# Gates of the last layer's cells for two node tiles at a time on half the rows of the array, and adjacency tiles fetched in pairs in the first sweep

## The diff under test

In sweep 5 the node tiles' states and node inputs are laid out so that tile t sits on partitions 0 to 63 and tile t + 4 on 64 to 127. Per node tile the gates were two matmuls over all 128 rows (192 and 448 columns). Now they are an edge matmul over 128 rows (192 columns), a state matmul over 64 rows (384 columns) and a node matmul over 64 rows (192 columns); two tiles on different rows and in different PSUM banks are issued in turn. The four pairs of a cell are issued behind fp32 products 1, 2 and 3 of the visit and behind its sign product 1; they were issued all at once behind the four fp32 products. The copy of the transposed inputs out of PSUM goes from ScalarE to VectorE, in two halves. In sweep 1 two tiles that find two neighbouring slots come in one transfer of 2 MB, 16 KB in a row per partition (`adj_t` is laid out in pairs, and the other sweeps read their 8 KB out of them); the accumulator's slot moves from 13 to 18.

```diff
-            def rest_gates(g, into):
-                nc.tensor.matmul(into[:, D:8 * D], ET[:, g, :], w_rest,
-                                 start=False, stop=True, skip_group_check=True).then_inc(gates_made, 1)
+            def half_rows(g):
+
+                h, t = divmod(g, G // 2)
+                return slice(h * D, h * D + D), t
+
+            def state_gates(g, into):
+
+                rows, t = half_rows(g)
+                return nc.tensor.matmul(into.rearrange("p (n c) -> p n c", n=2)[:, :, D:4 * D], ET[rows, 1, t, :], w_state[rows, :],
+                                        start=False, stop=False, skip_group_check=True)
+
+            def node_gates(g, into):
+
+                rows, t = half_rows(g)
+                return nc.tensor.matmul(into[:, 4 * D:7 * D], ET[rows, 0, t, :], w_node[rows, :],
+                                        start=False, stop=True, skip_group_check=True)
...
-            def cell_gates(u):
-                p, g0, g1 = CELLS[u]
-                pe.wait_ge(et_copied, u + 1)
-                pe.wait_ge(late_loaded, 16 * LATE_LOADS)
-                for g in range(g0, g1):
-                    if g >= g0 + 2:
-                        pe.wait_ge(gates_read, gates_before(u) + g - g0 - 1)
-                    edge_gates(u, g, gate_bank(u, g))
-                    rest_gates(g, gate_bank(u, g))
+            def gates_of_two(u, k):
+
+
+                mine = GATE_ORDER[u][2 * k:2 * k + 2]
+                if k == 0:
+                    pe.wait_ge(et_copied, 2 * u + 2)
+                    pe.wait_ge(late_loaded, 16 * LATE_LOADS)
+                else:
+                    pe.wait_ge(gates_read, gates_before(u) + 2 * k)
+                for n, g in enumerate(mine):
+                    edge_gates(u, g, gate_bank(u, n))
+                for n, g in enumerate(mine):
+                    state_gates(g, gate_bank(u, n))
+                for n, g in enumerate(mine):
+                    node_gates(g, gate_bank(u, n)).then_inc(gates_made, 1)
...
                         for q in range(Q):
                             last_product(vis, p, q, first)
-                        for u, at in enumerate(CELL_AT):
-                            if done == at + 1:
-                                cell_gates(u)
+                            for u in gates_of:
+                                if q:
+                                    gates_of_two(u, q - 1)
...
                         for q in range(Q):
                             last_sign_product(vis, p, q, first)
+                            for u in gates_of:
+                                if q == 1:
+                                    gates_of_two(u, Q - 1)
...
-            cell_gates(LAST_BUT_ONE)
+            gates_of_two(LAST_BUT_ONE, 0)
+            gates_of_two(LAST_BUT_ONE, 1)
...
-            def cell_turned(u):
-                p, g0, g1 = CELLS[u]
-                if u == LAST_BUT_ONE:
-                    g1 = G
-                act.wait_ge(et_made, u + 1)
-                nc.scalar.copy(ET[:, g0:g1, :].rearrange("p g c -> p (g c)"), mid[:, g0 * P:g1 * P])\
-                    .then_inc(et_copied, 1)
...
+            def keep_inputs(u):
+
+                p, g0, g1 = CELLS[u]
+                wait(et_made, u + 1)
+                for half in (slice(0, HALF), slice(HALF, SB)):
+                    step(V.tensor_copy, ET_all[:, half], mid[:, half]).then_inc(et_copied, 1)
+
             def read_gates(u):
                 p, g0, g1 = CELLS[u]
-                for g in range(g0, g1):
-                    wait(gates_made, gates_before(u) + g - g0 + 1)
+                for k, g in enumerate(GATE_ORDER[u]):
+                    wait(gates_made, gates_before(u) + k + 1)
                     tt(gates[:, g, :, :].rearrange("p n c -> p (n c)"),
-                       gate_bank(u, g), bias, ALU.add).then_inc(gates_read, 1)
+                       gate_bank(u, k), bias, ALU.add).then_inc(gates_read, 1)
...
+                two = [s for s in may if s % 2 == 0 and s + 1 in may and v.sweep == 1 and q % 2 == 0 and t
+                       and max(free_from[s], free_from[s + 1]) <= max(t - PAIR_AHEAD, -1) and until[t + 1] <= limit.get(s + 1, until[t + 1])]
...
+                    if t in TOGETHER:
+                        free(t + 1)
+                        sp.dma_start(ring[:, s:s + 2, :, :].rearrange("p s k i -> p (s k i)"), adj[at // 2])\
                             .then_inc(loaded[s], 16)
```

More of the change, by code:

```diff
@@ L33 @@
 SLOTS = 19
-ACC_SLOT = 13
+ACC_SLOT = 18
 LATE_SLOT = 14
@@ L39 @@
 KEPT_FROM = 4
+PAIR_AHEAD = 5
 Visit = namedtuple("Visit", "n sweep row col kind layer half")
@@ L56 @@
 LAST_CELL = len(CELLS) - 1
+GATE_ORDER = [[g for t in range(G // 2) for g in (t, t + G // 2) if g0 <= g < g1] for _, g0, g1 in CELLS]
 CELL_AT = [5, 9, 13, 17, 21, 25, 29]
@@ L175, in number_tiles @@
     slot, fill, pe_no, act_no, sign_no, dve_no, fix_no, scan_no = {}, {}, {}, {}, {}, {}, {}, {}
+    signal, together = {}, set()
     row_tiles = ROWS * Q
@@ L188, in number_tiles @@
         if v.n == FIRST_OF[2]:
-            free_from = {s: at for s, at in free_from.items() if s < ACC_SLOT or s > PT_SLOT + 1}
+            free_from = {s: at for s, at in free_from.items() if s < LATE_SLOT or s > PT_SLOT + 1}
             free_from[ACC_SLOT] = v.n * Q
@@ L201, in number_tiles @@
                      LATE_SLOT: ROWS * row_tiles, LATE_SLOT + 1: ROWS * row_tiles}
-            s = min((s for s, at in free_from.items() if at <= t and until[t] <= limit.get(s, until[t])),
-                    key=lambda s: (free_from[s], s))
+            if t - 1 in together:
+                s = slot[t - 1] + 1
+                signal[t], fill[t] = signal[t - 1], fill[t - 1]
+            else:
+                may = [s for s, at in free_from.items() if at <= t and until[t] <= limit.get(s, until[t])]
+                two = [s for s in may if s % 2 == 0 and s + 1 in may and v.sweep == 1 and q % 2 == 0 and t
+                       and max(free_from[s], free_from[s + 1]) <= max(t - PAIR_AHEAD, -1) and until[t + 1] <= limit.get(s + 1, until[t + 1])]
+                if two:
+                    together.add(t)
+                s = min(two, key=lambda s: (max(free_from[s], free_from[s + 1]), s)) if two \
+                    else min(may, key=lambda s: (free_from[s], s))
+                fills[s] += 1 if v.half is None else KK
+                signal[t], fill[t] = s, fills[s]
             slot[t] = s
             free_from[s] = until[t]
-            fills[s] += 1 if v.half is None else KK
-            fill[t] = fills[s]
             if v.sweep == 1:
@@ L232, in number_tiles @@
     assert len(scan_no) == ROWS * ROWS * Q
-    return slot, fill, pe_no, act_no, sign_no, dve_no, fix_no, scan_no
-SLOT, FILL, PE_NO, ACT_NO, SIGN_NO, DVE_NO, FIX_NO, SCAN_NO = number_tiles()
+    return slot, signal, together, fill, pe_no, act_no, sign_no, dve_no, fix_no, scan_no
+SLOT, SIGNAL, TOGETHER, FILL, PE_NO, ACT_NO, SIGN_NO, DVE_NO, FIX_NO, SCAN_NO = number_tiles()
 def last_tile(n):
@@ L288, in build @@
         acc = ring[:, ACC_SLOT, :, :]
-        EH = ring[:, 5, 0, :].rearrange("p (g c) -> p g c", g=G)
-        ET = ring[:, 5, 1, :].rearrange("p (g c) -> p g c", g=G)
+        EH = ring[:, 5, 0, :].rearrange("p (t n h c) -> p n h t c", t=G // 2, n=2, h=2)
+        EH_blocks = ring[:, 5, 0, :].rearrange("p (b c) -> p b c", b=G)
+        ET = ring[:, 5, 1, :].rearrange("p (t n i) -> p n t i", t=G // 2, n=2)
+        ET_all = ring[:, 5, 1, :]
         gates = ring[:, 6:8, :, :].rearrange("p s k i -> p (s k i)").rearrange("p (g n c) -> p g n c", g=G, n=2)
@@ L301, in build @@
         bias = later[:, HALF:HALF + 8 * D]
-        w_rest = later[:, 16 * D:23 * D]
+        w_state = later[:, 16 * D:22 * D]
         w_edge = later[:, 23 * D:26 * D]
@@ L333, in build @@
         turn_by = {2: both0[:, :], 3: ident[:, :], 4: both2[:, :], 5: both_g[:, :]}
+        w_node = sb("w_node", [P, 3 * D])
         wgt_sb = sb("wgt_sb", [D, D])
@@ L467, in tiles, with adj_tile @@
             return slice(row * G, row * G + G)
+        def adj_tile(n):
+            return adj[n // 2][:, n % 2 * KK * SB:n % 2 * KK * SB + KK * SB].rearrange("p (k i) -> p k i", k=KK)
         def a_rows(sweep):
@@ L497, in _, with free @@
             held = {}
+            def free(t):
+                s = SLOT[t]
+                if s in held:
+                    before = held[s]
+                    if before in PE_NO:
+                        wait(pe_used, "pe", PE_NO[before])
+                    if before in ACT_NO:
+                        wait(act_seen, "act", ACT_NO[before])
+                    if before in DVE_NO:
+                        wait(dve_added, "dve", DVE_NO[before])
+                elif s == ACC_SLOT:
+                    wait(folded, "folded", ROWS)
+                held[s] = t
             def load(vis):
@@ L501, in load @@
                     t = vis.n * Q + q
+                    if t - 1 in TOGETHER:
```

(96 more changed lines are left out.)

## The program it belongs to

```python
def gru_cell(x, h, w_ih, w_hh, b_ih, b_hh):
    gi = x @ w_ih.T + b_ih
    gh = h @ w_hh.T + b_hh
    ir, iz, inn = split(gi, 3); hr, hz, hn = split(gh, 3)
    r = sigmoid(ir + hr); z = sigmoid(iz + hz)
    n = tanh(inn + r * hn)
    return (1 - z) * n + z * h
...
x = layernorm(x + L0(x, adj))          # degrees: needs all of adj first
x = layernorm(x + 1 - 0.1 * x - 0.01 * sum(x * (adj @ x)))
x = layernorm(x + L2(x, adj))
# L3: edge cell from the counts of positive and negative neighbours' features (128 wide),
#     node cell from the attention's output (64 wide), both with state h = x (64 wide)
edge_output = gru_cell(node_support, h, ...)
node_output = gru_cell(edge_support, h, ...)
x = layernorm(x + d_edge * edge_output + d_node * node_output)
```

## Where the time went without the edit

| | |
|---|---|
| time, median of 3 runs | 2541.79 us (2539.16 to 2543.83) |
| the profiled execution | 2538.84 us, its span 2537.1 us |
| TensorE busy | 2315.4 us (91%) |
| ScalarE busy | 1578.8 us (62%) |
| VectorE busy | 1089.3 us (43%) |
| adjacency transfers | 784 of 1024 KB, 64 of 512 KB; 340 GB/s mean over the span |
| chain that ended last | TensorE 75%, DMA 12%, VectorE 8%, ScalarE 2% |

### One profiled run, no edit

How to read it: one execution, slowest core, us unless ns; L and a number is a source line. 1 busy time by engine, 2 the same in 40 slices (tenths; PEclk the granted TensorE clock), 3 DMA queues, 4 the chain that set the end, 5 groups by cost and what they waited for, 6 DMA issues and landing times.

```text
span 2537.1 us, 24466 instructions
## 1 busy us (share of the span) xinstructions
PE 2315.4 (91%) x8798; PEld 929.6 (37%) x8798; DVE 1089.3 (43%) x1289; ACT 1578.8 (62%) x1200; POOL 238.4 (9%) x253
## 2 busy tenths in 40 slices
PE   2456687899999999999999999999999999999997
PEld 0111122222344443344444434444444434444443
DVE  7899999899631102221111032211201034355454
ACT  7777777777665573966774704444534466656665
POOL 1132123223100000000000031000000020000000
PEclk9967888899999999999999999999999999999999
DMA  9999999999999899999898789776676597887884
GB/s 400 420 421 421 421 420 418 413 417 421 405 421 377 308 364 365 421 421 380 331 331 318 258 348 381 276 254 233 234 258 236 191 344 308 303 311 286 308 303 152
DMA packets 140687, 862.34 MB, mean 340 GB/s; under 512 B 22432, under 2 KB 22592, under 8 KB 40208
## 3 DMA queue, kind: packets, MB, share of 16 engines
q1 hardware_dynamic: 139792, 859.89, 87.3%
q0 software_dynamic: 768, 0.82, 0.1%
HBM read 858.55 MB, written 2.10 MB: 339 GB/s over the span
## 4 chain that ended last, share of the span: by engine, by line
PE 75%; DMA 12%; DVE 8%; ACT 2%; issue 1%; SPq 0%; DVEq 0%; POOL 0%; ACTq 0%; POOLq 0%
PE odd L710 21%; PE even L710 20%; DMA ring<-in_adj_t 12%; PE even L688 8%; DVE ring L1330 7%; PE tail L688 6%; PE mid L688 5%; PE tail L738 4%; PE even L697 2%; ACT signs L1118 2%; PE mid L950 2%; PE odd L738 2%; PE odd L719 1%; PE mid L731 1%; PE mid L946 1%
## 5 line engine op out<-in xcount | busy, mean ns | idle before, releaser
L1118 ACT ACTIVATE signs<-ring 128x2048 fp8e4<-128x2048 f32 x512 | 958.7, 1904 | 363.8 <-PE tail L738 161.9
L1330 DVE TENSOR_TENSOR ring<-ring 128x2048 f32<-128x2048 f32 (+3 forms) x317 | 622.3, 1963 | 50.3 <-DMA ring<-in_adj_t 26.5
L710 PE MATMUL odd<-ring,X 128*128 128x512 f32 x1216 | 526.4, 593 | 0.0
L1129 ACT ACTIVATE signs<-ring 128x2048 f16<-128x2048 f32 x256 | 488.7, 1909 | 19.5 <-issue 1.1
L710 PE MATMUL even<-ring,X 128*128 128x512 f32 x1152 | 498.8, 593 | 0.0
L688 PE MATMUL even<-ring,X 128*64 128x512 f32 x1472 | 351.8, 620 | 0.1
L710 PEld LDWEIGHTS odd<-ring,X 128*128 128x128 f32 x1216 | 230.3, 190 | 286.7 <-issue 284.7
L710 PEld LDWEIGHTS even<-ring,X 128*128 128x128 f32 x1152 | 218.0, 190 | 271.4 <-issue 269.9
L719 PE MATMUL odd<-signs,ones 128*32 128x512 fp8e4 x1024 | 123.2, 479 | 183.2 <-ACT signs L1118 182.8
L1330 DVE TENSOR_TENSOR ring<-odd,ring 64x512 f32<-64x512 f32 (+1 forms) x11 | 7.0, 639 | 500.0 <-PE odd L710 499.8
L688 PE MATMUL mid<-ring,X 128*64 128x512 f32 x896 | 216.0, 617 | 5.2 <-DMA ring<-in_adj_t 2.1
(11 more groups left out here) (183 smaller groups left out, 1237.7 us busy)
## 6 DMA issues: line engine op xcount, KB each, us to landing
ring<-in_adj_t SPq DMA_DIRECT2D x784, 1024.0 KB, 9.3
ring<-in_adj_t SPq DMA_DIRECT2D x64, 512.0 KB, 6.7
x_stage<-in_x SPq DMA_DIRECT2D x8, 256.0 KB, 12.1
out_y<-X SPq DMA_DIRECT2D x7, 256.0 KB, 8.4
out_y<-X SPq DMA_DIRECT2D x2, 128.0 KB, 2.0
x_stage<-in_bhhe POOLq DMA_DIRECT2D x1, 96.0 KB, 6.7
x_stage<-in_bhhn POOLq DMA_DIRECT2D x1, 96.0 KB, 8.4
ring<-in_bihe POOLq DMA_DIRECT2D x1, 64.0 KB, 6.2
```

The lines of the kernel that those rows point to most:

```text
L710: last = nc.tensor.matmul(into[:, h * HALF:h * HALF + HALF], X[:, k_tile + kk, :], src[:, kk, h * HALF:h * HALF + HALF], start=first and k ...
L1118: nc.scalar.activation(signs[:, (SIGN_NO[t] - 1) % SIGN_SLOTS, :, :], ring[:, SLOT[t], :, :], ACT.Sign, saturate=False)\
L1129: nc.scalar.activation(scanned[:, n % 2, :, :], ring[:, SLOT[t], :, :], ACT.Relu, scale=-1.0, accum_out=neg_seen[:, n:n + 1]).then_inc(act ...
L1330: return do(*operands, **options)
```

## Timing with the edit

Run time went up by 0.71%.

The changed kernel takes 2560.52 us (median of four runs, 2554.82 to 2561.49), the kernel before in the same comparison 2541.72 us: a ratio of 1.0071, 95% interval 1.0059 to 1.0083. It is slower by 18.8 us. The forecast was 2548 us, slower, with a range from 2531 to 2560; the median lies half a microsecond above the upper end of that range.

The account below looks back on a forecast made before the run. A sweep 5 cell was held bound by a loop through four engines, so the last gate's end counts. Seven cells +9 us, sweep 1 -3, last cell +0.5: 2548 us expected, range 2531 to 2560, slower at 0.53.

Parts of the forecast that it names:

- The step on the last gate's place: Sweep 5, per cell: gates save 0.4 to 1.6 us, two sign products before last pair cost 0.9 to 1.04 each.
- The second read: Sweep 5, behind each cell's last pair of gates: two reads come instead of one, 0.7 us more.
- The copy: Sweep 5: the copy that leaves ScalarE is not on the loop that bounds a cell; no cost given.
- The tail: End of the kernel: the last cell, serial at its end, adds about 0.5 us.
- The gain in sweep 1: Sweep 1: longer rows in a transfer can give little, -3 us, as DMA runs full and VectorE is busy.
- The rival in the prediction: Sweep 5: full row overlap and loop slack save 2.2 us per cell, transfers several more: 2522 us; faster had 0.27.

## Looking back

### Why the prediction had the direction and missed the size

**The main cause.** The change makes the cells' gates cheaper for TensorE (2.02 us for two tiles in place of 2 x 1.08) and puts the last of them later, and later is what counts. Behind the last gate stands a chain that is set by other engines: VectorE's read, the resets' tanh, candidates, cells, the root, and then four signs before the sign products that the next cell waits behind. With only two node tiles' gates of the old kernel moved behind two sign products, the time rose from 2540.6 to 2552.6 us. With the new gates moved one product forward, so that no sign product stands before the last of them, it fell from 2560.5 to 2551.4. TensorE's instructions were the same in each of these pairs, and the distance from the last gate to the next cell's scores did not move: 24.8 us with the old gates in both places (24.78 and 24.74 as means of seven cells), 25.6 with the new in both (25.57 and 25.60). So about half of the 18.8 us is the place of the last gate. The rest is for the most part a second read in that chain and the half cell near the end, both below.

**The step on the last gate's place was right, at the high end.** The prediction subtracted 0.4 to 1.6 us for shorter gates, added two sign products, and had +0.9 to +2.3 us for a cell together with the second read, which times seven is 6 to 16. Measured over seven cells in the two profiles: +9.2 us up to the last gate's end and +5.6 us behind it, 2.1 us for a cell. It took +9 for the seven; these two terms gave +14.8. In the third cell the gates became 0.9 us shorter (8.8 to 7.9), the products between them 0.3 longer (7.02 to 7.32), and the two sign products cost 1.84: the last gate ends 1.23 us later.

**The second read: right, 0.7 us.** Two tiles' gates now end together, and VectorE reads them one behind the other (0.67 and 0.70 us) before the resets may begin. From the last gate's end to the next scores the changed kernel takes 5.6 us more over the seven cells, and 5.7 with the pairs one product earlier. In the latter the last gate ends as early as before (16.94 us behind the transposes in the mean, 16.87 before), and it is still 10.7 us slower than the kernel before: about half of that is this stretch, and most of the rest is the half cell near the end, 47.5 us there in place of 42.4. That the stretch grew by the second read is read from the chain, where the steps behind the resets keep their length; no run took that read out alone.

**The copy: not seen.** The prediction held that the copy which leaves ScalarE is not on the chain. So it is for six cells. In the second cell VectorE has the end of another row before it: its copy there starts at 2157.21 us, three microseconds behind the transposes, and the first gates wait for it until 2158.74. That cell's last gate comes 2.0 us later than before, where the others' comes 1.2 later.

**The tail was mis-sized: 0.5 us forecast, 6.5 measured in the profiles.** The prediction looked at the last half cell. The cost is in the half before it. Its four tiles all lie on the same 64 rows, so nothing overlaps (states of a pair 1.48 us, where tiles on different rows take 0.84); its two pairs stand one behind the other and TensorE waits 1.24 us for the reads between them; and behind that wait the granted clock is 0.50, the lower level of 1.2 GHz, from 2509.9 to 2516.5 us, and records take up to twice as long. From the first of this half's gates to the last scores it is 29.7 us, where it was 24.1; with two sign products put between the pairs it is 25.0, at a granted clock of 1.00. In the timed runs that gave 2.4 us with overlapping intervals, so the tail's share of the total is shown by the traces only. The other 0.9 of the 6.5 us lie ahead of these gates.

**The gain in sweep 1: not resolved.** The prediction took -3 us. The transfers in pairs alone gave a ratio of 0.9992 with an interval of 0.9983 to 1.0001, which leaves room for a gain of some 4 us and for none: the 3 us are neither shown nor ruled out. In the same 80 us of sweep 1 the changed kernel moves 418 GB/s where it was 420, with VectorE busy 75.6 us where it was 74.25: neither has become lighter. Which of the two sets the pace there was not tried. The changed kernel's profile begins sweep 5 3 us sooner, but so does a kernel without pairs.

**The sum, and where luck comes in.** The forecast added +9, -3 and +0.5 to about 2548 us. In the profiles the terms were +14.8 for the cells and +6.5 for the tail. Taken at their upper ends, the prediction's own terms reach about 2555 us (2541.8 + 16 - 3 + 0.5); that its range went on to 2560, and so nearly held the result, left room for a tail whose cost it had not seen. The direction came from the right mechanism, the size at the end of the range did not.

**A difference that is not the change's: the clock.** From a cell's scores to the transposes it takes 13.25 us or, now and then, 14.87 (more in the first of the seven, 15.0 or 16.6, and in the slowest profile, up to 17.7). In the long ones the visit's first products run slowly behind a stretch in which TensorE waited for signs; the windows of the changed kernel show the stretch and the products behind it (granted clock third from the end; in the seven microseconds that follow it is 1.00 again):

```profile
2250.00:2258.00 8.00, 6.73 (x40) 4.32 (x39) 2.51 (x5) 8.00 (x6) 0.00 (x0) 0.95 0.97 356
2258.00:2263.00 5.00, 5.00 (x20) 1.88 (x20) 1.92 (x7) 4.97 (x4) 0.00 (x0) 0.74 0.76 282
```

The profile of the changed kernel has 3.2 us more of this than that of the kernel before (99.4 and 96.2 us over seven cells). It is no cost of the new gates that these profiles could show: the kernel with the transfers in pairs alone, whose gates are the old ones, has 99.3 us, and so has the old kernel with two gates later. The profiled execution of the kernel before took 2538.8 us, less than its median of 2541.7.

**The rival in the prediction** (full overlap and slack in the loop, 2522 us) fell on both counts. The state gates of two tiles on different rows took 0.84 us where full overlap of the 1.48 would give 0.74, but a cell's gates took 7.9 us, near the prediction's own 7.8 and not the rival's 6.6; and there was no slack: by as much as a last gate was moved, the next cell's start moved with it.

### What to carry to other kernels

Where a small stage's result goes round several engines before the next round may begin, ask when its last piece ends, not what all its pieces cost; a cheaper stage spread over the work around it can end later. Place such a stage as early as its inputs allow, and let its last piece be one that needs one step behind it, not two. And two single profiles that differ by 3 us in 2540 do not show a gain: look whether a kernel without the change differs by as much.

### What the runs showed of the hardware

Two fp32 matmuls of 64 x 384 on different halves of the array's rows took 0.84 us, and two on the same half 1.48, at a granted clock of 1.00: 1.76 times as fast, although both records of one tile are issued before the other tile's. The Trainium skill, page "TensorE: Matmul & The Clock Gate", section "Why this matters for your kernels", says that matmuls with few rows run concurrently when their operands are sliced onto distinct row groups; this trace agrees, with that number for two tiles.

A pair's edge matmuls took 0.85 us where they followed fp32 products, which write half the columns each, and 0.65 where they followed sign products over the whole array: 0.2 us for the change. The old gates show the same: a tile's edge matmul took 0.52 us behind fp32 products and, with two tiles moved behind sign products, 0.33 there. The Trainium skill, page "TensorEngine Tiling (Array Packing)", section "Key Properties", says that changing the tiling mode drains TensorE; the 0.2 us fit that, though no run here separates a drain from a weight load that could not be hidden.

In the tail, TensorE's granted clock was 1.00 up to a wait of 1.24 us for VectorE's reads and fell to 0.50 within two microseconds behind it, in the changed kernel and again in the kernel with each pair one product earlier; with the wait filled by two sign products it stayed at 1.00 there. Waits of 0.76 us for signs are followed by such a fall in some cells and not in others.
